# Routing and halting hidden units on 32 columns of the array, one product per 128 tokens

## The diff under test

The weights of both hidden layers keep their 32 columns. Each product over 512 tokens becomes four over 128 tokens; the one for tokens 128q to 128q+127 writes partitions 32q to 32q+31 of the bank. `g1` and `hh` become 128 x 128, and the activations that write them cover 128 partitions by 128 columns. The logits are one product of `g1` with a block-diagonal weight of 32 columns, added to the product of the identity with a bias block; that one is issued ahead of the wait for `g1`. The halting output becomes four products over 128 columns, each with its own weights of 128 rows, in which the rows of one block only are not zero; in the halves of the last job they use 64 rows. `w32` grows from 136 to 576 columns, `wrh` shrinks from 256 to 64, and the two memsets of `g1` on GpSimd go.

```diff
-W_R1, W_H1 = 0, P
-W_RH = 2 * P
+W_R1, W_H1 = 0, RHID
+W_RH = 2 * RHID
+W_R2, W_BR, W_H2 = 0, TILES * EXPERTS, 2 * TILES * EXPERTS
+W_S32 = W_H2 + TILES * P
...
-        w32s = sb("w32s", [P, EXPERTS + P])
+        w32s = sb("w32s", [P, W_S32])
...
-        g1 = sb("g1", [P, TOK])
+        g1 = sb("g1", [P, P])
...
-                pool.memset(g1[:, :], 0.0)
...
-                pool.memset(ones[R_CONV:R_CONV + 3, :], 1.0)
-                pool.memset(g1[RHID:RHID + 1, :], 1.0).then_inc(columns_set, 1)
+                pool.memset(ones[R_CONV:R_CONV + 3, :], 1.0).then_inc(columns_set, 1)
...
-            hh = buf("hh", [P, TOK])
+            hh = buf("hh", [P, P])
...
+            def quarters(half):
+
+                return range(TILES) if half is None else range(half * HALVES, (half + 1) * HALVES)
+
+            def rows(half):
+
+                return slice(0, P) if half is None else slice(half * HID, (half + 1) * HID)
...
                 def route_hidden(c):
                     dst = bank(N["route", c])
                     pe.wait_ge(S["kept"], N["turn", c])
-                    pe.matmul(dst[:, :], wrh[:, W_R1:W_R1 + P], x3T(c), start=True, stop=True).then_inc(S["full"], 1)
+                    for q in range(TILES):
+                        ins = pe.matmul(dst[q * RHID:(q + 1) * RHID, 0:P], wrh[:, W_R1:W_R1 + RHID], x3T(c)[:, q * P:(q + 1) * P], start=True, stop=True)
+                    ins.then_inc(S["full"], 1)
 
                 def logits(c):
                     dst = bank(N["logits", c])
+                    at = dst[:, 0:TILES * EXPERTS]
+                    pe.matmul(at, ident, w32s[:, W_BR:W_BR + TILES * EXPERTS], start=True, stop=False)
                     pe.wait_ge(S["kept"], N["route", c])
-                    if c == 0:
-                        pe.wait_ge(columns_set, 3)
-                    for q in range(TILES):
-                        at = dst[:, q * EXPERTS:(q + 1) * EXPERTS]
-                        ins = pe.matmul(at, g1[:, q * P:(q + 1) * P], w32s[:, 0:EXPERTS], start=True, stop=True)
-                    ins.then_inc(S["full"], 1)
+                    pe.matmul(at, g1[:, :], w32s[:, W_R2:W_R2 + TILES * EXPERTS], start=False, stop=True).then_inc(S["full"], 1)
...
                     elif what == "h1":
-                        ins = pe.matmul(dst[:, at], wrh[:, W_H1:W_H1 + P], xn[:, at], start=True, stop=True)
+                        for q in quarters(half):
+                            ins = pe.matmul(dst[q * RHID:(q + 1) * RHID, 0:P], wrh[:, W_H1:W_H1 + RHID], xn[:, q * P:(q + 1) * P], start=True, stop=True)
...
                         pe.wait_ge(S["kept"], N["tail", j, "h1", half])
-                        ins = pe.matmul(dst[:, at], w32s[:, EXPERTS:EXPERTS + P], hh[:, at], start=True, stop=True)
+                        for q in quarters(half):
+                            w = W_H2 + q * P
+                            ins = pe.matmul(dst[:, q * P:(q + 1) * P], w32s[rows(half), w:w + P], hh[rows(half), :], start=True, stop=True)
...
-                act.activation(g1[0:RHID, :], src[0:RHID, :], ACT.Gelu, bias=vec[0:RHID, V_BR1:V_BR1 + 1]).then_inc(S["kept"], 1)
+                act.activation(g1[:, :], src[:, 0:P], ACT.Gelu, bias=vec[:, V_BR1:V_BR1 + 1]).then_inc(S["kept"], 1)
...
-                        act.activation(hh[:, at], src[:, at], ACT.Gelu, bias=vec[:, V_BH1:V_BH1 + 1]).then_inc(S["kept"], 1)
+                        act.activation(hh[rows(half), :], src[rows(half), 0:P], ACT.Gelu, bias=vec[rows(half), V_BH1:V_BH1 + 1]).then_inc(S["kept"], 1)
```

More of the change, by code:

```diff
@@ L1836, in layouts @@
                            col(f["a_time_mix_receptance"]), f["e_b_f1"].reshape(2, P).T, f["e_expert_b1"][list(SEATS)].reshape(PAIRS, P).T,
-                           np.concatenate([f["e_b_s1"], f["e_b_s1"]]).reshape(P, 1), col(f["e_b_r1"]), col(f["e_b_h1"]),
+                           np.concatenate([f["e_b_s1"], f["e_b_s1"]]).reshape(P, 1), col(np.tile(f["e_b_r1"].ravel(), TILES)), col(np.tile(f["e_b_h1"].ravel(), TILES)),
                            col(f["e_mu"]), col(f["e_integration_weight"]), f["e_b_s2"].reshape(3, P).T, col(f["e_b_f2"]), np.pad(masks, ((0, P - R_ALL), (0, 0)))], 1)
@@ L1843, in layouts, with each @@
     s1 = f["e_w_s1"].reshape(2, P, HID)
-    whole = lambda w: np.pad(w, ((0, 0), (0, P - w.shape[1])))
-    w_c = np.concatenate([whole(f["e_w_r1"]), whole(f["e_w_h1"]), f["e_w_f1"], f["e_w_f2"].reshape(2, P, P).transpose(1, 0, 2).reshape(P, -1),
+    def each(w):
+        rows, cols = w.shape
+        out = np.zeros((TILES * rows, TILES * cols), np.float32)
+        for q in range(TILES):
+            out[q * rows:(q + 1) * rows, q * cols:(q + 1) * cols] = w
+        return out
+    w_c = np.concatenate([f["e_w_r1"], f["e_w_h1"], f["e_w_f1"], f["e_w_f2"].reshape(2, P, P).transpose(1, 0, 2).reshape(P, -1),
                           e1[0], e1[1], s1[0], s1[0], s1[1], s1[1], f["e_expert_w2"][list(SEATS)].reshape(PAIRS, P, CTRL).transpose(1, 0, 2).reshape(P, -1)], 1)
@@ L1852, in layouts @@
         "d_skip": f["m_D_skip"].reshape(1, INNER), "w_c": w_c, "w64": np.concatenate([f["e_w_s2"], np.pad(f["e_w_s2"][:, P:], ((0, 0), (P, 0)))], 0),
-        "w32": np.concatenate([np.pad(np.concatenate([f["e_w_r2"], f["e_b_r2"].reshape(1, EXPERTS)], 0), ((0, P - RHID - 1), (0, 0))),
-                               np.pad(np.repeat(f["e_w_h2"], P, 1), ((0, P - RHID), (0, 0)))], 1), "const": const,
+        "w32": np.concatenate([each(f["e_w_r2"]), np.tile(f["e_b_r2"].reshape(1, EXPERTS), (P, TILES)), each(np.repeat(f["e_w_h2"], P, 1))], 1), "const": const,
     }
```

## The program it belongs to

```python
logits = gelu(xf @ w_r1 + b_r1) @ w_r2 + b_r2      # w_r1 128x32, w_r2 32x8
top_p, top_i = top_k(softmax(logits), 2)
for _ in range(2):
    ...                                            # shared and routed experts: x_next, v_next
    halt = sigmoid(gelu(x_next @ w_h1 + b_h1) @ w_h2 + b_h2)   # w_h1 128x32, w_h2 32x1
    refined = gelu(x_next @ w_f1 + b_f1) @ w_f2 + b_f2
    integrated = integrated + halt * refined * integration_weight
    v = v_next
```

## Baseline

| | |
|---|---|
| median of three runs | 423.88 us (423.8 to 424.86) |
| profiled execution, own time | 423.85 us |
| its span in the profile | 422.0 us |
| mean granted TensorE clock | 0.991 of full speed |
| TensorE busy | 392.8 us, 93% of the span |
| VectorE busy | 329.2 us, 78% |
| ScalarE busy | 195.4 us, 46% |
| chain that ended last, by engine | TensorE 67%, VectorE 24%, ScalarE 3% |

### Profiler output for the unedited kernel

The page is one execution under the profiler, slowest core; times in us unless marked ns, Lnnn a source line. Parts: engine busy times, 40 slices in busy tenths (PEclk is TensorE's granted clock), DMA queues, the critical chain, the costliest instruction groups (busy, mean ns, idle before and its releaser), DMA issues.

```text
span 422.0 us, 4423 instructions
## 1 busy us (share of the span) xinstructions
PE 392.8 (93%) x1507; PEld 218.5 (52%) x1507; DVE 329.2 (78%) x673; ACT 195.4 (46%) x321; POOL 35.0 (8%) x50
## 2 busy tenths in 40 slices
PE   7785988899999999999999998999999999999993
PEld 3342656687966485354555543344644434444372
DVE  4899999998964995989988898698645872374586
ACT  3354669563156413636165464263058436334432
POOL 2123324211000000000000000000000000000002
PEclk9999899999999999999999999999999999999997
DMA  7400000040000000000000000000000000000001
GB/s 241 165 1 2 0 1 0 2 162 2 0 2 0 2 0 0 2 0 1 2 1 0 2 0 25 0 1 2 0 0 2 26 1 0 2 0 0 2 0 50
DMA packets 5031, 7.31 MB, mean 17 GB/s; under 512 B 913, under 2 KB 3858, under 8 KB 4882
## 3 DMA queue, kind: packets, MB, share of 16 engines
q1 hardware_dynamic: 4176, 5.13, 3.6%
q10 hardware_dynamic: 834, 1.91, 1.3%
HBM read 5.99 MB, written 1.05 MB: 17 GB/s over the span
## 4 chain that ended last, share of the span: by engine, by line
PE 67%; DVE 24%; ACT 3%; issue 2%; DMA 1%; POOL 1%; SPq 0%; POOLq 0%; DVEq 0%; ACTq 0%
PE ring L1386 23%; PE ring L1366 7%; PE ring L1381 4%; PE bankA L198 4%; DVE e2v L968 3%; PE ring L1368 3%; PE bankA L300 2%; PE timebank L300 2%; PE bankA L274 2%; PE specbank L274 2%; PE ring L1411 2%; PE ring L1404 2%; PE ring L1412 1%; PE ring L1406 1%; PE ring L1415 1%
## 5 line engine op out<-in xcount | busy, mean ns | idle before, releaser
L1386 PE MATMUL ring<-hm,wc 128*128 128x512 f32 (+1 forms) x252 | 108.6, 580 | 0.0
L1386 PEld LDWEIGHTS ring<-hm,wc 128*128 128x128 f32 x252 | 46.1, 190 | 61.0 <-issue 54.1
L1599 DVE SCALAR_TENSOR_TENSOR hm<-xtm,cst,h 128x512 f32<-128x512 bf16 x48 | 33.2, 747 | 2.1 <-ACT h L1503 2.1
L1515 ACT ACTIVATE gts<-ring 128x512 f32<-128x512 f32 (+1 forms) x18 | 9.9, 550 | 48.0 <-PE ring L1386 48.0
L1503 ACT ACTIVATE h<-ring,vec 128x512 f32<-128x512 f32 x32 | 21.7, 686 | 18.3 <-PE ring L1368 16.2
L198 PE MATMUL bankA<-wconv,h2w 128*128 128x256 f32 x128 | 30.0, 380 | 0.0
L198 PEld LDWEIGHTS bankA<-wconv,h2w 128*128 128x128 f32 x128 | 24.0, 191 | 3.3
L1366 PE MATMUL ring<-zs,wc 128*128 128x512 f32 x40 | 20.6, 597 | 2.0 <-DVE zs L1689 2.0
L1512 ACT ACTIVATE sps<-ring 128x512 f32<-128x512 f32 x16 | 9.6, 597 | 25.9 <-PE ring L1386 25.9
L1381 PE MATMUL ring<-hm,wc 64*128 64x512 f32 (+1 forms) x84 | 20.7, 571 | 0.4 <-DVE hm L1599 0.4
L1687 DVE SCALAR_TENSOR_TENSOR f2e<-hl,f2e 128x512 f32<-128x512 f32 (+1 forms) x9 | 5.7, 631 | 19.2 <-ACT hl L1549 19.1
(11 more groups left out here) (284 smaller groups left out, 818.6 us busy)
## 6 DMA issues: line engine op xcount, KB each, us to landing
wc<-in_w_c SPq DMA_DIRECT2D x1, 1664.0 KB, 7.2
out<-xall SPq DMA_DIRECT2D x8, 128.0 KB, 1.9
cst<-in_const ACTq DMA_DIRECT2D x1, 838.5 KB, 8.1
wc<-in_x_feat SPq DMA_DIRECT2D x1, 768.0 KB, 9.1
wc<-in_k_time ACTq DMA_DIRECT2D x1, 512.0 KB
bconv<-in_bcast SPq DMA_DIRECT2D x1, 512.0 KB, 9.7
wc<-in_x_feat ACTq DMA_DIRECT2D x1, 256.0 KB, 4.0
wa<-in_w_a SPq DMA_DIRECT2D x1, 256.0 KB, 4.0
```

The lines of the kernel that those rows point to most:

```text
L1386: ins = pe.matmul(dst[:, at], wc[:, w:w + P], hm[:, seat(j, made + g - 1), at], start=False, stop=(g == PAIRS - 1))
L1515: act.activation(dst[:, slot, at], src[:, at], ACT.Tanh, scale=0.5).then_inc(S["kept"], 1)
L1599: dve.scalar_tensor_tensor(hm[:, seat(j, k), :], picked, cst[:, C_EG + g:C_EG + g + 1], h[:, g, :], ALU.is_equal, ALU.mult).then_inc(S["hm ...
```

## Measured

New time over old: 0.994, so faster.

| | before | changed |
|---|---|---|
| median of four runs | 423.90 us (423.80 to 424.86) | 421.51 us (420.89 to 422.05) |
| ratio to before, 95% interval | | 0.994 (0.9921 to 0.9959) |
| profiled execution, own time | 423.85 us | 420.89 us |
| its span | 422.0 us | 418.7 us |
| TensorE busy | 392.8 us | 387.9 us |

The changed kernel is 2.4 us faster. Single runs of either kernel lie in two groups about 1 us apart; both profiled executions are of the lower group, so between them the difference is 3.0 us.

What follows compares the result with a forecast made beforehand. The prediction took TensorE to set the end where the change acts. Its terms, -1.6 - 2.8 + 0.5 + 0.4 = -3.5 us, of which perhaps 0.5 falls into waits for VectorE, gave 420.9 us, range 419.2 to 424.0.

Steps and rivals of the forecast that it cites:

- Logits: Routing's logits: two products, 0.4 us, in place of four pairs of passes, 0.79 us; 0.4 less, four times, 1.6 us.
- Four column groups at a time: Routing and halting hidden products: four column groups run together, 0.6 us with shape changes; 0.25 less, eleven times, 2.8 us.
- its changes of shape: Around each hidden product: changing the array's shape before and after it costs 0.3 us for both changes.
- What falls into waits: Over the whole kernel: of the 3.5 us saved, perhaps 0.5 us falls into waits for VectorE.
- The halting output: Halting output in whole jobs: eight passes of 128 columns take 0.9 us against 0.87; some 0.5 us lost over seven jobs.
- the changes of shape of the 64-row products: Halting output in the last job's halves: the array changes shape four times near the end, about 0.4 us lost.
- The way to the other side: Hidden products: fp32 column products run one behind another, eleven times +3.6 us, about 427 us with halting output; slower 0.11.

## Review

### Why the prediction was right in sum, and where it was wrong

The kernel became 2.4 us faster, where 3.0 were forecast, inside the range.

**The main cause.** TensorE sets the end of this kernel, and routing and logits take less of it: with halting put back to the old form alone the kernel took 421.25 us, no slower than the whole change beside it (421.98; the two profiled executions took 420.96 and 420.94); with routing and logits put back it took 423.88 us, ratio 0.9996 (0.9987 to 1.0005) to the kernel before.

**Logits, right.** The prediction gave two products in place of four 0.4 us, that is 0.4 less for each chunk. The new ones take 0.36 us from start to start against 0.79. By the starts in the two traces logits are worth about 0.45 us in three chunks and 0.58 in the fourth, 1.9 us against the 1.6 of the prediction, the larger part of the 2.68 us of routing and logits.

**Four column groups at a time, right.** The prediction read from bf16 passes on column halves that groups of columns run together, and priced the hidden product at 0.6 us with its changes of shape. The eight fp32 passes start within 0.145 us, and the product costs 0.55 us against 0.86: 0.35 to the next start, 0.10 empty ahead of it and 0.10 in which the next product waits for weights. The 0.35 end in 0.10 empty too, since the last pass starts at 0.145 and a pass takes 0.11; so the changes of shape cost the 0.3 us of the prediction. (Its 0.2 for the columns and 0.3 for the changes add up to 0.5, and not to its 0.6.) With all four products sent to one column group, and TensorE's products unchanged in number and size, the passes start within 0.78 us, each product costs 0.64 us more, and the kernel took 424.89 us, more than before. The Trainium skill, in TensorEngine Tiling (Array Packing), section Key Properties, says that tiles of the array can load weights and multiply in parallel, and that a change of the tiling mode drains TensorE; the trace agrees with both, with 0.145 us against 0.78 for the first and 0.10 us empty for the second.

**What falls into waits: the step that failed.** The prediction counted eleven savings and took off "perhaps 0.5" us for waits for VectorE. Product by product TensorE saves 0.31 us seven times in halting and 0.31 to 0.50 in the four routes, about 3.9 us in all where 2.8 were forecast. About 1.8 us of it arrive, so waits take some 2.1, four times the forecast, and about two thirds of that are waits for ScalarE, for which it had no term. In jobs 3, 5 and 6 the whole 0.31 us is lost to ScalarE: the refinement's second layer needs `hf`, and behind the softplus activations ScalarE loads a table for 1.28 us before it can write it. In the kernel before, TensorE came to the second layer just as `hf` was ready. The gelu of the hidden units, which became shorter, stands behind `hf` in ScalarE's order and could not help. In chunk 1 the route's 0.50 us go into a wait for the masks of VectorE, in chunk 3 about as much into a wait for ScalarE's `g1`, in job 2 0.26 into VectorE. The waits of TensorE in the changed kernel name them (us in total, times, longest; L1388 reads the masks, L1419 is the second layer, L1411 the first):

```profile
PE ring L1388 <- DVE hm L1609: 0.9, 1, 0.9
...
PE ring L1419 <- ACT hf L1552: 0.9, 3, 0.3
...
PE ring L1411 <- ACT g L1480: 0.5, 1, 0.5
```

and in the kernel before the first of them is shorter, and the other two are not there:

```profile
PE ring L1381 <- DVE hm L1599: 0.4, 1, 0.4
```

**The halting output, wrong in size both ways.** In whole jobs the prediction took off 0.5 us for eight passes in place of two; the starts lose 0.03 us a job, 0.2 in all, since eight passes at 0.11 us are as long as two at 0.43. In the last job it took off 0.4 us for the changes of shape of the 64-row products; that job lost 0.69. That eats what halting had won: up to there the changed kernel is 0.71 us ahead of the one with halting put back, and 0.02 us at the end. With these products on all 128 rows, the other half's rows meeting zeros, the last residual sum comes 0.53 us sooner, in a job that began 0.04 later, and the profiled execution took 420.42 us against 420.94; its median, 420.36, is the lowest of all. So the 64-row products cost 0.57. The other 0.12 fit the narrow hidden products of the halves, which the prediction put at nothing: from the first layer's second product to the second layer it is 0.87 us with them (407.43 to 408.29) and 0.86 before (411.03 to 411.89), and the second layer then waits 0.10 for weights. No run put these alone back.

So a larger saving (1.9 and 3.9 us where 1.6 and 2.8 were forecast) and a larger loss (2.1 us in waits and 0.7 in the last job where 0.5 and 0.4 were) met near the forecast sum: that the time came out close is luck. The time alone would not have shown that half of the change, as it was built, is worth nothing.

**The way to the other side.** The prediction's strongest case, products one behind another at about 427 us, is what the kernel with one column group is: it took 424.89 us, since there too waits took up most or all of six of the eleven losses. (Eleven times the 0.3 us that it gave each product are 3.3, and not its 3.6.)

### What to carry to other kernels

Products with 32 columns of weights can be sent to four column groups and then cost the columns of one, but the changes of the array's shape at both ends have a price, here some 0.3 us of the 0.55: put narrow products where that is less than what they save, and don't change the shape near the end of a chain for a product that gains nothing by it. A saving on the busiest engine counts only until the next wait: go through its places one by one, and look at each for what is ready only just in time in the trace before. Two halves of a change should be timed apart, since a sum near the forecast says nothing of its terms.

### What the runs showed of the hardware

Narrow weights by themselves save nothing here: with one column group eight fp32 passes of 128 columns start 0.11 us apart, as far as passes with 128 columns of weights do (0.91 us for eight in the halting output). Eight passes on four groups start within 0.145 us, about the distance of two.

A change between products on 128 rows and on 64 costs no less than one between columns: from one halting output of the halves to the next it is 1.70 us on 64 rows (409.35 to 411.05) and 1.31 us on 128 (409.37 to 410.68), so the changes at both ends of one cost 0.39 us, against some 0.3 us around a hidden product on 32 columns.
